# Adding the causal mask on VectorE, in the instruction that takes the row maximum, instead of on TensorE

## What was changed

TensorE no longer multiplies the identity by the mask. The mask is kept in f32 as 128 x 1024 (zeros, and in the last 256 columns the two masked tiles). For a unit of a given width VectorE runs one instruction that reads the scores from PSUM and the last columns of the mask from SBUF, writes -(scores + mask) back to the same place in PSUM, and hands out the minimum of each row, which is the negated maximum. The exponential then takes its input with a scale of -1. The bf16 identity and its making on GpSimd go, GpSimd zeroes 768 columns of the mask, and the small tiles of the layer-norm statistics move into the memory of Zv.

```diff
--- before.py
+++ after.py
@@ -107,7 +107,7 @@
 SPLIT_SLOTS, BIAS_SLOTS = (2, 4), {8: (2, 0), 9: (3, 1)}
 AHEAD_WORDS = 6 * KT * P + KT * (E + NAG)
 STEPS_PER_VECTOR = KT // len(LATE_SLOTS)
-BEHIND_WORDS = 6 * KT * P + 2 * KT * P + 2 * (4 * OWN * P + 2 * S) + TT * 4 * D + 2 * 12 * 2 * P + 2 * S + 2 * HALF + 2 * P + E + 2 * P + P // 2 + P
+BEHIND_WORDS = 6 * KT * P + 2 * KT * P + 2 * (4 * OWN * P + 2 * S) + TT * 4 * D + 2 * 12 * 2 * P + 2 * S + 2 * HALF + 2 * P + E + S
 
 EARLY_RING = 8
 NORM_ACT = 2
@@ -279,8 +279,8 @@
         Zs, Zv = sb("Zs", [P, HALF]), sb("Zv", [P, HALF])
         ctx_lo = sb("ctx_lo", [D, 2 * P])
         acc = sb("mod_acc", [P, E])
-        ident16, mask16 = sb("ident16", [P, P], BF16), sb("mask16", [P, 2 * P], BF16)
-        mask_i = ctx.enter_context(nc.sbuf_tensor("mask_i", [P, 2 * P], I32))
+        mask = sb("mask", [P, S])
+        mask_i = mask[:, S - 2 * P:S].bitcast(I32)
         assert nc.sbuf_base == behind_at
         late_w = sb("late_w", [P, 2, E])
 
@@ -292,8 +292,9 @@
         mask_f = Zs[:, 0:2 * P]
         c_in, c_exp, c_silu = sb("c_in", [P, KT]), sb("c_exp", [P, KT]), sb("c_silu", [P, KT])
         negmax, rowsum, rinv = sb("negmax", [P, UNITS]), sb("rowsum", [P, UNITS]), sb("rinv", [P, UNITS])
-        st, dm = sb("st", [P, TT, 4, 3]), sb("dm", [P, TT, 4])
-        mean, rstd, var, hvar, rtmp, shift = [sb(n, [P, TT]) for n in ("mean", "rstd", "var", "hvar", "rtmp", "shift")]
+        st = Zv[:, 0:TT * 12].rearrange("p (t a c) -> p t a c", t=TT, a=4)
+        dm = Zv[:, TT * 12:TT * 16].rearrange("p (t a) -> p t a", t=TT)
+        mean, rstd, var, hvar, rtmp, shift = [Zv[:, TT * i:TT * i + TT] for i in range(16, 22)]
 
         def psum(name, shape):
             return ctx.enter_context(nc.psum_tensor(name, shape, F32))
@@ -505,13 +506,11 @@
         def _(pool):
 
             pool.memset(identf[:, :], 0.0).then_inc(consts_a, 1)
-            pool.memset(ident16[:, :], 0.0).then_inc(consts_a, 1)
+            pool.memset(mask[:, 0:S - 2 * P], 0.0).then_inc(consts_a, 1)
             pool.memset(ones[:, :], 1.0).then_inc(consts_a, 1)
-            pool.iota(mask_i[:, :], pattern=[[1, 2 * P]], base=0, channel_multiplier=-1).then_inc(consts_ready, 1)
+            pool.iota(mask_i, pattern=[[1, 2 * P]], base=0, channel_multiplier=-1).then_inc(consts_ready, 1)
             pool.wait_ge(consts_a, 3)
             pool.affine_select(out=identf[:, :], in_=identf[:, :], compare_op=ALU.not_equal, fill=1.0,
-                               base=0, pattern=[[-1, P]], channel_multiplier=1).then_inc(consts_ready, 1)
-            pool.affine_select(out=ident16[:, :], in_=ident16[:, :], compare_op=ALU.not_equal, fill=1.0,
                                base=0, pattern=[[-1, P]], channel_multiplier=1).then_inc(consts_ready, 1)
 
             def split_w(pair, part):
@@ -552,8 +551,6 @@
                     pe.wait_ge(qklo_done, val(n + 1, 2 * QK, 0))
 
                     pe.wait_ge(qx_done, val(n, 32, 32))
-                    if n == 0:
-                        pe.wait_ge(mask_ready, 2)
                 if n == 0 and u == 2:
 
                     pe.wait_ge(zs_done, zs_count(0, V0))
@@ -565,13 +562,9 @@
                 for half in range((width + HALF - 1) // HALF):
                     c0 = half * HALF
                     w = min(HALF, width - c0)
-                    diagonal = c0 + w == width
                     out, keys = psS[u % 2][:, c0:c0 + w], Ks[par][:, head, c0:c0 + w]
                     pe.matmul(out, Qs[par][:, head, q], keys, start=True, stop=False)
-                    last = pe.matmul(out, Qx[par][:, head, q], keys, start=False, stop=not diagonal)
-                    if diagonal:
-                        last = pe.matmul(psS[u % 2][:, width - 2 * P:width], ident16[:, :], mask16[:, :],
-                                         start=False, stop=True)
+                    last = pe.matmul(out, Qx[par][:, head, q], keys, start=False, stop=True)
                 last.then_inc(scores_done, 1)
 
             def transposes(n, u):
@@ -765,7 +758,7 @@
                         last = projection_step(psO[t][half], t, half, k, product, False, product == LO_HI)
                 last.then_inc(o_done, 1)
 
-            pe.wait_ge(consts_ready, 3)
+            pe.wait_ge(consts_ready, 2)
             for k in range(KT):
                 own_transposes(k)
             pe.wait_ge(early_sum, KT - 3)
@@ -823,7 +816,7 @@
 
                     seen = val(n, CHUNKS, CHUNK0[u - 1]) if u >= 2 else val(n - 1, CHUNKS, CHUNK0[UNITS - 1 + u])
                     act.wait_ge(tp_done, seen)
-                act.activation(Pb[:, u % 2, 0:width], psS[u % 2][:, 0:width], ACT.Exp, bias=negmax[:, u:u + 1],
+                act.activation(Pb[:, u % 2, 0:width], psS[u % 2][:, 0:width], ACT.Exp, bias=negmax[:, u:u + 1], scale=-1.0,
                                accum_out=rowsum[:, u:u + 1]).then_inc(exp_done, 1)
 
             def pt_hi(n, u):
@@ -940,7 +933,7 @@
             first_w_hi(1, W_in[:, 1, :, :])
             act.wait_ge(first_v_loaded, 16)
             first_w_hi(2, first_v_in)
-            act.wait_ge(consts_ready, 3)
+            act.wait_ge(consts_ready, 2)
             act.activation(ones_r[:, :], ones[:, :], ACT.Copy).then_inc(ones_ready, 1)
             for i, (half, k) in enumerate(FIRST_STEPS):
                 if half == OWN_HALF and k in (0, 4, 6):
@@ -1014,8 +1007,12 @@
 
             def row_max(n, u):
                 dve.wait_ge(scores_done, val(n, UNITS, u + 1))
-                dve.tensor_reduce(negmax[:, u:u + 1], psS[u % 2][:, 0:key_tiles(u) * P], AX.X, ALU.max,
-                                  negate=True).then_inc(max_done, 1)
+                width = key_tiles(u) * P
+                if n == 0 and u == 0:
+                    dve.wait_ge(mask_ready, 2)
+
+                dve.tensor_tensor_reduce(psS[u % 2][:, 0:width], psS[u % 2][:, 0:width], mask[:, S - width:S], -1.0, -MASKED,
+                                         ALU.add, ALU.min, negmax[:, u:u + 1]).then_inc(max_done, 1)
 
             def invert(n, u):
                 dve.wait_ge(exp_done, val(n, UNITS, u + 1))
@@ -1089,11 +1086,11 @@
 
 
             step = chain_of(mask_chain)
-            dve.wait_ge(consts_ready, 3)
+            dve.wait_ge(consts_ready, 2)
             dve.wait_ge(limit_loaded, 16)
-            step(dve.tensor_copy(mask_f, mask_i[:, :]))
-            dve.tensor_scalar(mask16[:, 0:P], mask_f[:, 0:P], 0.0, MASKED, ALU.is_gt, ALU.mult).then_inc(mask_ready, 1)
-            dve.tensor_scalar(mask16[:, P:2 * P], mask_f[:, P:2 * P], limit[:, 0:1], MASKED, ALU.is_gt, ALU.mult
+            step(dve.tensor_copy(mask_f, mask_i))
+            dve.tensor_scalar(mask[:, S - 2 * P:S - P], mask_f[:, 0:P], 0.0, MASKED, ALU.is_gt, ALU.mult).then_inc(mask_ready, 1)
+            dve.tensor_scalar(mask[:, S - P:S], mask_f[:, P:2 * P], limit[:, 0:1], MASKED, ALU.is_gt, ALU.mult
                               ).then_inc(mask_ready, 1)
 
 
```

## The program it belongs to

```python
q, k, v = split_heads(x @ Wq.T), split_heads(x @ Wk.T), split_heads(x @ Wv.T)
scores = jnp.einsum('bhqd,bhkd->bhqk', q, k)
causal = jnp.tril(jnp.ones((s, s), dtype=bool))
scores = jnp.where(causal, scores, -jnp.inf)
attn = jax.nn.softmax(scores / jnp.sqrt(jnp.float32(D)), axis=-1)
ctx = jnp.einsum('bhqk,bhkd->bhqd', attn, v)
```

## The kernel as it stood

| | before |
|---|---|
| median of 3 runs | 549.08 us |
| the profiled execution | 547.57 us; its span on the slowest core 545.8 us |
| spans of the 8 cores | 542.9 to 545.8 us |
| granted TensorE clock, mean by core | 0.975 to 0.988 |
| busy: TensorE (PE) | 497.0 us, 91% |
| busy: VectorE (DVE) | 406.6 us, 75% |
| busy: ScalarE (ACT) | 272.8 us, 50% |
| busy: GpSimd (POOL) | 107.0 us, 20% |
| row maxima on VectorE (line 1017), 64 instructions | 52.4 us (22.0 on psA, 30.4 on psB) |
| mask matmuls on TensorE (line 573) | 64, the first at 78.6, the last at 436.3 us |

### Its profile

The page is one execution under the profiler, slowest core; times in us unless marked ns, Lnnn a source line. Parts: engine busy times, 40 slices in busy tenths (PEclk is TensorE's granted clock), DMA queues, the critical chain, the costliest instruction groups (busy, mean ns, idle before and its releaser), DMA issues. The chain is left out here.

```text
span 545.8 us, 7404 instructions; the slowest of 8 cores (542.9 to 545.8 us)
## 1 busy us (share of the span) xinstructions
PE 497.0 (91%) x2680; PEld 417.8 (77%) x2680; DVE 406.6 (75%) x724; ACT 272.8 (50%) x507; POOL 107.0 (20%) x60
## 2 busy tenths in 40 slices
PE   0577799999999999999998999999997999999995
PEld 0465678778887877887786888888875877898995
DVE  5999558957865985885698578577788686995753
ACT  1557667645564744565554446555439436331220
POOL 1035642111100201111030111101007900001110
PEclk9979889999999999999998999999998899999998
DMA  7996223811612242160335609021846051000011
GB/s 226 344 341 205 74 67 105 218 40 40 181 51 78 90 142 77 62 172 15 102 118 129 179 25 272 15 77 43 276 145 214 1 175 39 1 1 40 5 67 44
DMA packets 16291, 61.33 MB, mean 112 GB/s; under 512 B 2304, under 2 KB 2688, under 8 KB 15232
## 3 DMA queue, kind: packets, MB, share of 16 engines
q1 hardware_dynamic: 16256, 60.87, 36.1%
HBM read 54.57 MB, written 2.10 MB: 104 GB/s over the span
## 5 line engine op out<-in xcount | busy, mean ns | idle before, releaser
L623 PE MATMUL psX<-hT_hi,W_hi 128*128 128x512 f32 x280 | 114.3, 408 | 0.0
L623 PE MATMUL psX<-hT_lo,W_hi 128*128 128x512 f32 x280 | 110.6, 395 | 0.0
L623 PE MATMUL psX<-hT_hi,W_lo 128*128 128x512 f32 x280 | 110.6, 395 | 0.0
L522 POOL TENSOR_TENSOR W_lo<-W_in,W_hi 128x1024 fp32r<-128x1024 f32 x21 | 51.3, 2446 | 249.9 <-ACT W_hi L912 249.9
L838 ACT ACTIVATE PT_hi<-psT 128x512 fp32r<-128x512 f32 (+1 forms) x96 | 47.3, 526 | 60.3 <-PE psT L588 59.9
L623 PEld LDWEIGHTS psX<-hT_hi,W_lo 128*128 128x128 f32 x280 | 52.9, 189 | 11.1
L1027 DVE TENSOR_SCALAR Pb<-Pb,rinv 128x256 f32<-128x256 f32 (+1 forms) x64 | 61.2, 956 | 0.3
L623 PEld LDWEIGHTS psX<-hT_lo,W_hi 128*128 128x128 f32 x280 | 53.3, 190 | 9.1
L623 PEld LDWEIGHTS psX<-hT_hi,W_hi 128*128 128x128 f32 x280 | 53.1, 190 | 9.0
L1035 DVE TENSOR_TENSOR PT_lo<-psT,PT_hi 128x512 fp32r<-128x512 f32 (+1 forms) x96 | 54.3, 591 | 3.7 <-ACT PT_hi L838 3.4
L588 PE MATMUL psT<-identf,Pb 128*128 128x128 f32 x320 | 48.5, 281 | 4.9 <-DVE PT_lo L1035 4.9
(11 more groups left out here) (266 smaller groups left out, 1014.9 us busy)
## 6 DMA issues: line engine op xcount, KB each, us to landing
late_w<-in_wlate SPq DMA_DIRECT2D x32, 512.0 KB, 5.0
W_in<-in_wqkv SPq DMA_DIRECT2D x23, 512.0 KB, 3.4
early_w<-in_wearly SPq DMA_DIRECT2D x16, 512.0 KB, 18.1
Ww_in<-in_w SPq DMA_DIRECT2D x4, 1160.0 KB, 8.9
xn<-in_x SPq DMA_DIRECT2D x8, 512.0 KB, 13.1
Qx<-Qs SPq DMA_DIRECT2D x16, 256.0 KB, 3.9
Wo_in<-in_wo SPq DMA_DIRECT2D x4, 1024.0 KB, 8.6
xt<-in_x SPq DMA_DIRECT2D x4, 512.0 KB, 4.6
```

Of the source, the lines that this page charges most:

```text
L522: pool.tensor_tensor(out=W[1][:, part, :, :], in0=W_in[:, n % 2, :, :], in1=W[0][:, part, :, :].bitcast(F32), op=ALU.subtract).then_inc(w_ ...
L623: last = pe.matmul(out, weight, moving, start=i == 0, stop=i == ZMM - 1)
```

## Forecast, written ahead of the run

The prediction took TensorE to bound the attention phase (78 to about 440 us): 549.1 - 7.7 us of matmul slots + 1.4 us of added TensorE waits = 542.8 us, range 541.0 to 547.0.

## Timing with the edit

Faster: a run takes 0.84% less time than it did.

The changed kernel takes 544.13 us, the median of 4 runs (543.66 to 544.99), against 548.89 us (548.14 to 549.41, 4 runs): ratio 0.9916, 95% interval 0.9898 to 0.9934. The kernel became 4.8 us faster.

A forecast was written before the change was run, and what follows sets the result against it.

The forecast's parts named there:

- TensorE bounds the attention, and a slot is worth 0.12 us, not the recorded 0.28: Attention, 78 to about 440 us: TensorE sets the pace; each mask matmul removed frees 0.12 us, 7.7 us over 64 units.
- the new VectorE instruction streams at the old rate: Score maxima on VectorE: the two-operand instruction expected as fast as the plain maximum, 679 ns for 512 keys, 1223 for 1024.
- the rival, half the rate and a slower kernel: VectorE maxima: 52 us become some 105, 13 us reach TensorE as waits, kernel near 554.5 us; chance of slower 0.12.
- it occupies VectorE 0.05 to 0.2 us longer per unit, 3 to 13 us in all: Each unit's new VectorE instruction: extra time for the PSUM write and handing out the minimum, with about 14 us free per 50.
- the forecast of at most 0.1 us more: Way from scores to exponentials to transposes: longer by no more than about 0.1 us net per unit.
- 1 to 2 us of waits come back: TensorE in the attention: added waits, put down to VectorE's longer work, give back 1 to 2 us; 1.4 in the sum.
- all 64 units save their slot: All score units, last pair of heads included: each saves 0.12 us on TensorE, 7.7 us in total.
- a busy share of 55.88 of 60 us: Last pair of heads: TensorE's busy time in a 60 us window, cited as showing that TensorE sets the pace there too.
- TensorE's clock stays as it was: TensorE's clock: the prediction says nothing of it and has no term for a change.

## Afterwards

### Why the prediction was nearly right, and where it was off

The main cause of the outcome is the TensorE slot that each of the 64 score units no longer needs, in a stretch where TensorE sets the pace. With the mask matmuls taken out of the old kernel and nothing put in their place, the first seven of the eight pairs of heads took 320.4 us against 326.1; with the full change they took 321.0. With VectorE's new instruction and a matmul of zeros on TensorE they took 326.7.

- **That TensorE bounds the attention, and a slot is worth 0.12 us, not the recorded 0.28: right.** In the seven pairs, 56 units, TensorE's busy time fell by 7.0 us, 0.125 us a unit.
- **That the new VectorE instruction streams at the old rate: right.** 1024 keys took 1232 ns against 1223. So the rival, half the rate and a slower kernel, did not come. **That it occupies VectorE 0.05 to 0.2 us longer per unit, 3 to 13 us in all: too high.** The read-out behind each is recorded with 141 ns, but with the new instruction and a matmul of zeros in the mask matmul's place, VectorE was busy only 0.8 us longer over 56 units. What grew is the delay from the start of the maximum to the exponential, by 0.06 us in the unit compared (0.73 to 0.79). The missing matmul outweighs it: from the last score matmul to the exponential it is 1.22 us after against 1.29 before, so the forecast of at most 0.1 us more held.
- **That 1 to 2 us of waits come back: right in size for seven pairs, wrong in cause, so the size was partly luck.** 2.0 us of new idle time showed on TensorE. The prediction put it down to VectorE's extra work, but that costs 0.6 us by itself. With the mask matmuls out and VectorE unchanged, 1.5 us of idle time came back: TensorE reaches waits for ScalarE's and VectorE's copies earlier, and those engines are no faster.
- **That all 64 units save their slot: the step that failed.** The last pair's 8 units were counted with about 1 us of slots and saved 0.1 us at best: 32.8 us against 32.9. In an 11.4 us stretch of this pair, at full clock, ScalarE sets the pace. Windows (length, busy us of PE, PEld, DVE, ACT, POOL; clock) of this stretch, from a copy by ScalarE to the matmul on the last piece of the output weights; first before, core 0, then with the mask matmuls out of the old kernel, core 1:

```profile
409.72:421.10 11.38, 7.68 (x41) 4.80 (x39) 9.95 (x12) 11.38 (x20) 9.78 (x4) 1.00 0.67 256
```

```profile
406.87:418.26 11.39, 7.54 (x38) 4.58 (x37) 9.96 (x12) 11.39 (x20) 9.78 (x4) 1.00 0.69 255
```

ScalarE works without a break, and TensorE's last wait in the stretch, for ScalarE to round the output weights, is 1.43 us in both. The matmul behind it starts 16.0 us into the pair in both, so the slots saved ahead of it are lost; only the part behind it became shorter, from 16.90 to 16.65 us. The whole pair took 32.7 us with the mask matmuls out and no clock loss, and 32.8 with the full change and TensorE's idle gaps filled. The prediction read a busy share of 55.88 of 60 us as TensorE being the bound in this pair. The row was of a core whose clock had dropped to 0.94, but at full clock, on core 0, the share is nearly as high (columns as above):

```profile
380.00:440.00 60.00, 55.03 (x309) 44.70 (x309) 49.38 (x74) 33.96 (x62) 24.83 (x10) 1.00 0.51 184
```

The 60 us are too wide a window: they average that stretch, where TensorE is busy for 7.68 of 11.38 us, with others where it is hardly ever idle.

- **That TensorE's clock stays as it was: not said, but assumed, and wrong in the last pair.** After the change it fell there on all 8 cores, before on 2. A fall late in the pair cost nothing on core 1, since it stood in place of the wait for the weights; an early and a late one together cost 1.2 us on core 4 (34.0 against 32.8).

The sum, from traces: -5.7 us (TensorE, seven pairs), +0.6 (VectorE), and, against the 32.9 us of the kernel before at full clock, between -0.1 and +1.5 for the last pair, by core; the times measured moved by 4.8 us, where 6.3 were forecast. In the mean of the eight cores of the two profiles, the seven pairs gave 5.0 us, the last pair cost 0.5 and the span fell by 4.6. Of the missing 1.5 us some 0.5 lies in the seven pairs (6.7 for their matmuls less 1.2, seven eighths of the waits allowed for, makes 5.5, and 5.0 came), the rest in the last one, through ScalarE's stretch and the falls of the clock. Which core is the slowest also varies by when it starts on the scores: its first reciprocal stood at 79.0 to 82.4 us in these two traces.

Open: why the clock falls more often in the last pair. Falls showed on 3 of 16 cores with a mask or zero matmul in every unit, on 15 of 16 with none, on 6 of 8 with it in the last pair alone, on 1 of 4 with the gaps filled. None of these four cores fell late in the pair, so the idle time ahead of it seems to take part, but with the same instructions in the last pair, the kernel with the zero matmul in every unit had falls on 1 of 8 cores and the one with it in that pair alone on 6 of 8, so where in time the gaps lie seems to matter as well; that was not tried.

### What to carry to other kernels

On the engine that sets the pace, count an instruction by the distance between its neighbours' starts, and take off a share for waits that the engine will now reach earlier: here 7.2 us of slots gave 5.7 us. Do that sum stage by stage: a stage in which another engine works without a break (here ScalarE, for 11.4 us) gives nothing, and a busy share over a wide window (here 55 of 60 us) hides it. Moving an addition into an instruction that already streams the same data was nearly free here: it cost 0.6 us over 56 units, and what it added is the read-out of the result, 0.06 us until the exponential could start.

### What the runs showed of the hardware that was not expected

A row minimum with an addition, a scale and a write back to PSUM ran as fast as a plain row maximum: 680 against 679 ns for 512 elements, 1232 against 1223 for 1024, with one source in PSUM and one in SBUF. The read-out that follows it is recorded with 141 ns, but VectorE's next instruction started 0.61 us behind the start of the 512-element operation, just as behind the plain maximum.

TensorE's granted clock dropped to its lower level (1.2 of 2.4 GHz) inside a stretch where the engine still seems mostly busy. On core 4 after the change it had waited 1.29 us at 393.4, then worked without a gap, and at 399.71 it ran 16 matmuls of one column, which take 1.84 us:

```profile
394.71 0.39 PE L597 MATMUL psPV<-PT_hi,Vs 128*128 128x256 f32 x1 [1.29 <-DVE PT_lo L1032]
...
399.71 1.84 PE L714 MATMUL psPV<-ones,mod_acc 128*128 128x1 f32 x16
...
402.39 1.06 PE L633 MATMUL psPV<-identf,Zv 128*128 128x128 f32 x4 [0.27 <-DVE mod_cols L1160]
403.10 0.78 PE L616 MATMUL psX<-hT_hi,W_hi 128*128 128x512 f32 x1
403.67 0.63 PE L616 MATMUL psX<-hT_lo,W_hi 128*128 128x512 f32 x1
```

From 403.10 on, a 512-column matmul takes 0.63 to 0.78 us, where it took 0.39 us at full clock; from 402.50 to 405.70 the granted clock is 0.50, and TensorE is busy for all of these 3.2 us. A busy engine in the records was no safe sign here that the clock stays up.
